# Sandwich of two attentions and a top-2 MoE on one core: experts' parameters resident in SBUF, routing prepared two blocks ahead, eight row buffers, four accumulators

## The edit

The parameters of all eight experts are loaded once, during the routing, into one tile of SBUF. ScalarE and VectorE read the tile's expert number into a register and slice that tile by it; VectorE copies the down weights of the expert to a small buffer from which TensorE reads. The row buffers become eight. In the routing the moments and the root of block n+2 come ahead of the scatter of block n, and two of the four small GpSimd operations of the root go to VectorE, merged with a third. In the combination both additions and the shift are VectorE's, GpSimd does the root and the addition of `x1`, the loads have three buffers (the first 128 columns of the row buffers, whose rows are 132 wide) and the accumulators are four.

```diff
-        rows = [sb(f"rows{i}", [P, QT, ROW]) for i in range(4)]
-        params = [sb(f"params{i}", [P, PARAMS]) for i in range(3)]
+        rows = [sb(f"rows{i}", [P, QT, ROW]) for i in range(8)]
+        params = sb("params", [P, EXPERTS * PARAMS])
+        w_down = [sb(f"w_down{i}", [P, HC, D]) for i in range(3)]
-        y0 = [sb(f"y0_{i}", [P, QT, D]) for i in range(2)]
-        y1 = [sb(f"y1_{i}", [P, QT, D]) for i in range(2)]
-        acc = [sb(f"acc{i}", [P, QT, D]) for i in range(2)]
+        y0, y1 = [r[:, :, 0:D] for r in rows[0:3]], [r[:, :, 0:D] for r in rows[3:6]]
+        acc = [sb(f"acc{i}", [P, QT, D]) for i in range(4)]
...
         @block.sync
+            for x in range(EXPERTS):
+                sp.dma_start(params[:, PARAMS * x:PARAMS * (x + 1)], t["expert_params"][x]).then_inc(params_loaded, 16)
...
             for i in range(TILES):
                 row = sp.value_load(tile_row[0:1, i:i + 1], ...)
-                wait(sp, returned[i % 4], 16 * QT * (i // 4))
-                sp.dma_start(rows[i % 4][:, :, :], tile_rows(row)).then_inc(rows_loaded[i % 4], 16)
-                x = sp.value_load(tile_expert[0:1, i:i + 1], min_val=0, max_val=EXPERTS - 1)
-                wait(sp, w_split, i - 2)
-                wait(sp, down_made, i - 2)
-                sp.dma_start(params[i % 3][:, :], t["expert_params"][x]).then_inc(params_loaded[i % 3], 16)
+                wait(sp, returned[i % 8], 16 * QT * (i // 8))
+                sp.dma_start(rows[i % 8][:, :, :], tile_rows(row)).then_inc(rows_loaded[i % 8], 16)
...
             for n in range(BATCH):
-                wait(sp, second_added, n - 1)
+                wait(sp, second_added, n - 2)
...
-                if n > 1:
-                    sp.wait_ge(out_ready, n - 1)
-                    sp.dma_start(tokens(t["out"], n - 2), acc[n % 2][:, :, :]).then_inc(out_stored[n % 2], 16)
+                if n > 2:
+                    sp.wait_ge(out_ready, n - 2)
+                    sp.dma_start(tokens(t["out"], n - 3), acc[(n - 3) % 4][:, :, :]).then_inc(out_stored[(n - 3) % 4], 16)
...
         @block.tensor
             def down(i):
                 pe.wait_ge(hidden_made, HC * (i + 1))
                 wait(pe, down_taken, i - 1)
-                w = params[i % 3][:, 2 * HIDDEN:].rearrange("p (c d) -> p c d", c=HC)
+                pe.wait_ge(w_copied, i + 1)
+                w = w_down[i % 3]
...
         @block.scalar
             def upper(i):
-                act.wait_ge(params_loaded[i % 3], 16 * (i // 3 + 1))
+                first = act.value_load(tile_expert[0:1, i:i + 1], min_val=0, max_val=EXPERTS - 1) * PARAMS
                 wait(act, up_made, HC * (i - 1))
-                nc.scalar.activation(w_parts[i % 2][:, HI, :].bitcast(F32R), params[i % 3][:, 0:2 * HIDDEN], ACT.Copy)\
+                nc.scalar.activation(w_parts[i % 2][:, HI, :].bitcast(F32R), params[:, bass.ds(first, 2 * HIDDEN)],
...
         @block.vector
             def moments(n):
...
+                nc.vector.tensor_tensor(square[:, :], mom[:, :, 0], mom[:, :, 0], ALU.mult).then_inc(squared, 1)
+                dve.wait_ge(squared, n + 1)
+                wait(dve, rooted, n - 1)
+                nc.vector.scalar_tensor_tensor(out=mean_square[n % 2][:, :], in0=square[:, :], scalar=RMS_EPS,
+                                               in1=mom[:, :, 1], op0=ALU.add, op1=ALU.add).then_inc(mean_ready, 1)
...
             def normalise(n):
-                dve.wait_ge(rms_chain, 4 * (n + 1))
+                dve.wait_ge(rooted, n + 1)
                 wait(dve, scattered[n % 2], 16 * PICKS * QT * (n // 2))
...
             moments(0)
+            moments(1)
             normalise(0)
             for n in range(BATCH):
                 exponents(n)
-                if n + 1 < BATCH:
-                    moments(n + 1)
+                if n + 2 < BATCH:
+                    moments(n + 2)
...
             def lower_parts(i):
                 dve.wait_ge(w_upper, i + 1)
                 wait(dve, up_made, HC * (i - 1))
-                nc.vector.tensor_tensor(w_parts[i % 2][:, LO, :].bitcast(F32R), params[i % 3][:, 0:2 * HIDDEN],
+                first = dve.value_load(tile_expert[0:1, i:i + 1], min_val=0, max_val=EXPERTS - 1) * PARAMS
+                nc.vector.tensor_tensor(w_parts[i % 2][:, LO, :].bitcast(F32R), params[:, bass.ds(first, 2 * HIDDEN)],
                                         w_parts[i % 2][:, HI, :], ALU.subtract).then_inc(w_split, 1)
+                wait(dve, down_made, i - 2)
+                nc.vector.tensor_copy(w_down[i % 3][:, :, :].rearrange("p c d -> p (c d)"),
+                                      params[:, bass.ds(first + 2 * HIDDEN, HC * D)]).then_inc(w_copied, 1)
...
             def sum_up(n):
+                dve.wait_ge(y0_loaded[n % 3], 16 * (n // 3 + 1))
+                wait(dve, out_stored[n % 4], 16 * (n // 4))
+                nc.vector.tensor_tensor(acc[n % 4][:, :, :], h_all[:, n, :, :], y0[n % 3][:, :, :], ALU.add)\
+                  .then_inc(first_added, 1)
                 dve.wait_ge(first_added, n + 1)
-                dve.wait_ge(y1_loaded[n % 2], 16 * (n // 2 + 1))
-                nc.vector.tensor_tensor(acc[n % 2][:, :, :], acc[n % 2][:, :, :], y1[n % 2][:, :, :], ALU.add)\
+                dve.wait_ge(y1_loaded[n % 3], 16 * (n // 3 + 1))
+                nc.vector.tensor_tensor(acc[n % 4][:, :, :], acc[n % 4][:, :, :], y1[n % 3][:, :, :], ALU.add)\
                   .then_inc(second_added, 1)
...
+            def shift(n):
+                dve.wait_ge(out_rstd, n + 1)
                 wait(dve, out_normed, n - 1)
+                nc.vector.scalar_tensor_tensor(out=shift2[n % 2][:, :], in0=mom2[n % 2][:, :, 0], scalar=-1.0,
+                                               in1=rstd2[n % 2][:, :], op0=ALU.mult, op1=ALU.mult).then_inc(out_shift, 1)
...
         @block.gpsimd
             def root(n):
-                k = 4 * n
-                pool.wait_ge(prep_dve, 2 * (n + 1))
-                wait(pool, picked0, n - 1)
-                wait(pool, picked1, n - 1)
-                nc.gpsimd.tensor_tensor(square[:, :], mom[:, :, 0], mom[:, :, 0], ALU.mult).then_inc(rms_chain, 1)
...
+                pool.wait_ge(mean_ready, n + 1)
+                wait(pool, picked0, n - 2)
+                wait(pool, picked1, n - 2)
+                nc.gpsimd.tensor_tensor(rms[n % 3][:, :], mean_square[n % 2][:, :], half[:, :], ALU.pow).then_inc(rooted, 1)
...
             root(0)
+            root(1)
             for n in range(BATCH):
-                if n + 1 < BATCH:
-                    root(n + 1)
+                if n + 2 < BATCH:
+                    root(n + 2)
                 scatter(n)
...
+            def close(n):
+                pool.wait_ge(out_normed, n + 1)
+                pool.wait_ge(x1_loaded, 16 * BATCH)
+                nc.gpsimd.tensor_tensor(acc[n % 4][:, :, :], acc[n % 4][:, :, :], x1_all[:, n, :, :], ALU.add)\
+                  .then_inc(out_ready, 1)
+
             for n in range(BATCH):
+                pool.wait_ge(out_moments, n + 1)
+                nc.gpsimd.tensor_scalar(small2[n % 2][:, :], mom2[n % 2][:, :, 1], LN_EPS, None, ALU.add)\
+                  .then_inc(out_small, 1)
+                pool.wait_ge(out_small, n + 1)
                 wait(pool, out_normed, n - 1)
+                nc.gpsimd.tensor_tensor(rstd2[n % 2][:, :], small2[n % 2][:, :], half[:, :], ALU.pow).then_inc(out_rstd, 1)
+                if n > 0:
+                    close(n - 1)
+            close(BATCH - 1)
```

More of the change, by code:

```diff
@@ L997, in experts_program @@
         square = sb("square", [P, QT])
-        rms = [sb(f"h_rms{i}", [P, QT]) for i in range(2)]
+        mean_square = [sb(f"mean_square{i}", [P, QT]) for i in range(2)]
+        rms = [sb(f"h_rms{i}", [P, QT]) for i in range(3)]
         picked = [[sb(f"picked{i}_{k}", [P, QT, ROW]) for k in range(PICKS)] for i in range(2)]
@@ L1048, in experts_program @@
         small2 = [sb(f"out_small{i}", [P, QT]) for i in range(2)]
+        shift2 = [sb(f"out_shift{i}", [P, QT]) for i in range(2)]
         rstd2 = [sb(f"out_rstd{i}", [P, QT]) for i in range(2)]
@@ L1065, in experts_program @@
         prep_dve = sem("prep_dve")
-        rms_chain = sem("rms_chain")
+        squared, mean_ready, rooted = sem("squared"), sem("mean_ready"), sem("rooted")
         picked0, picked1 = sem("picked0"), sem("picked1")
@@ L1075, in experts_program @@
         filled = sem("filled")
-        rows_loaded = [sem(f"rows_loaded{i}") for i in range(4)]
-        params_loaded = [sem(f"params_loaded{i}") for i in range(3)]
+        rows_loaded = [sem(f"rows_loaded{i}") for i in range(8)]
+        params_loaded = sem("params_loaded")
         turned, h_upper, h_split = sem("turned"), sem("h_upper"), sem("h_split")
-        w_upper, w_split = sem("w_upper"), sem("w_split")
+        w_upper, w_split, w_copied = sem("w_upper"), sem("w_split"), sem("w_copied")
         gate_made, gate_taken = sem("gate_made"), sem("gate_taken")
```

(135 more changed lines are left out.)

## The program it belongs to

```python
def _moe(x, w_router, wg, wu, wd):          # x is rmsnorm(h) * g2, 8 experts, hidden 384
    logits = xf @ w_router
    probs = softmax(logits)
    topw, topi = top_k(probs, 2)
    topw = topw / sum(topw)
    combine = sum(one_hot(topi, 8) * topw[..., None], axis=1)
    g = silu(einsum('td,xdh->txh', xf, wg))
    u = einsum('td,xdh->txh', xf, wu)
    eo = einsum('txh,xhd->txd', g * u, wd)
    return einsum('txd,tx->td', eo, combine)

y = h + _moe(rmsnorm(h, g2), ...)
out = x1 + layernorm(y)
```

## Where the time went without the edit

| What | us |
|---|---|
| time, median of 3 runs | 2893.49 (2886.65 to 2893.83) |
| profiled execution: its own time / its span | 2879.59 / 2877.8 |
| attentions, up to the start of `experts_program` | 2088 |
| last scatter of the routing landed | at 2408.1 |
| first product of the experts / last product ended | at 2417.8 / at 2761.1 |
| last scatter back landed | at 2773.8 |
| end of the span | 2877.8 |

### Profiler output for the unedited kernel

How to read it: one execution, slowest core, us unless ns; L and a number is a source line. 1 busy time by engine, 2 the same in 40 slices (tenths; PEclk the granted TensorE clock), 3 DMA queues, 4 the chain that set the end, 5 groups by cost and what they waited for, 6 DMA issues and landing times. The chain is left out here.

```text
span 2877.8 us, 60395 instructions
## 1 busy us (share of the span) xinstructions
PE 2040.1 (71%) x15467; PEld 894.6 (31%) x15467; DVE 1778.5 (62%) x6149; ACT 1534.6 (53%) x2969; POOL 1245.7 (43%) x2130
## 2 busy tenths in 40 slices
PE   3888888888888888887788878888811114888830
PEld 1233223322222223222222222222211113777730
DVE  3788778777778787676666766766433333444433
ACT  1687777777777777665555655655511112333322
POOL 1355444444444454443333433433235553444445
PEclk9999999999999999889877988987755556999975
DMA  4344344444434443234322342343030003444433
GB/s 112 94 118 115 102 103 124 106 113 101 113 101 116 106 109 78 64 76 93 68 63 64 88 84 64 74 88 69 14 106 30 31 30 115 137 142 144 138 101 117
DMA packets 238590, 266.81 MB, mean 93 GB/s; under 512 B 22247, under 2 KB 200249, under 8 KB 238073
## 3 DMA queue, kind: packets, MB, share of 16 engines
q1 hardware_dynamic: 229144, 244.09, 33.1%
q0 software_dynamic: 9088, 18.89, 1.9%
HBM read 149.24 MB, written 115.20 MB: 92 GB/s over the span
## 5 line engine op out<-in xcount | busy, mean ns | idle before, releaser
L615 ACT ACTIVATE probs<-score_b 128x640 f32<-128x640 f32 (+4 forms) x2048 | 1114.1, 568 | 640.9 <-PE score_b L470 357.6
L742 DVE CUSTOM_DVE_ANT_0 junk<-score_a,decay 128x512 bf16<-128x512 f32 x1024 | 683.7, 686 | 230.4 <-PE score_a L447 218.1
L447 PE MATMUL score_a<-near 48*128 48x512 bf16 (+3 forms) x1552 | 567.6, 379 | 236.8 <-DVE maxima L742 156.2
L488 PE MATMUL heads_sum<-probs,values 128*9 128x256 f32 (+3 forms) x6144 | 562.9, 472 | 0.1
L447 PEld LDWEIGHTS score_a<-near 48*128 48x128 bf16 x1552 | 146.1, 95 | 793.2 <-DVE maxima L742 557.9
L742 DVE CUSTOM_DVE_ANT_0 junk<-score_a,causal 128x128 bf16<-128x128 f32 (+3 forms) x528 | 252.3, 488 | 197.2 <-PE score_a L447 173.7
L470 PE MATMUL score_b<-near 51*128 51x512 bf16 (+3 forms) x1024 | 310.6, 344 | 82.1 <-ACT probs L615 78.5
L868 POOL TENSOR_SCALAR_AFFINE_SELECT probs<-probs 128x512 f32<-128x512 f32 x256 | 163.1, 637 | 436.9 <-ACT probs L615 436.5
L861 POOL TENSOR_SCALAR_AFFINE_SELECT probs<-probs 128x512 f32<-128x512 f32 x256 | 175.7, 686 | 370.8 <-ACT probs L615 370.7
L464 PE MATMUL score_b<-near 51*128 51x128 bf16 (+3 forms) x1024 | 306.9, 309 | 2.3 <-ACT probs L615 1.4
L466 PE MATMUL score_b<-far 51*128 51x512 bf16 (+3 forms) x1024 | 295.8, 303 | 0.0
(11 more groups left out here) (201 smaller groups left out, 3241.9 us busy)
## 6 DMA issues: line engine op xcount, KB each, us to landing
near<-split_terms SPq DMA_DIRECT2D x128, 384.0 KB, 7.9
split_terms<-parts SPq DMA_DIRECT2D x96, 384.0 KB, 2.9
split_terms<-parts SPq DMA_DIRECT2D x96, 256.0 KB, 3.1
far<-split_terms SPq DMA_DIRECT2D x256, 96.0 KB, 2.4
params<-in_expert_params SPq DMA_DIRECT2D x39, 576.0 KB, 4.7
split_terms<-parts SPq DMA_DIRECT2D x96, 128.0 KB, 3.2
rows<-gathered_rows SPq DMA_DIRECT2D x39, 264.0 KB, 2.7
x_in<-in_x SPq DMA_DIRECT2D x32, 256.0 KB, 3.0
```

The source lines that it names most:

```text
L447: nc.tensor.matmul(ps[:, 0:keys], head_rows(par, Q_UP, h, TERM_ROWS)[:, P * qt:P * (qt + 1)], head_rows(par, K_DOWN, h, TERM_ROWS)[:, 0:ke ...
L488: last = nc.tensor.matmul(heads_sum[32 * j:32 * j + HD + 1, first:end], values[par][:, kt, HEADS_PER_GROUP * g + j, :], probs[:, slot, at: ...
L615: nc.scalar.activation(probs[:, u, 0:wide], score_b[u % 2][:, first:first + wide], ACT.Exp).then_inc(b_exped, 1)
L742: nc.vector.tensor_tensor_reduce(out=junk[:, u % 4, 0:keys], in0=ps[:, 0:keys], in1=table, scale=1.0, scalar=NEG, op0=op, op1=ALU.max, acc ...
```

## Forecast, written ahead of the run

The prediction took each of three stages as bound by a loop between engines: routing 7, experts 57 plus 3 for the first tile, combination 25, together 92 us less than 2893.5, giving 2801 us, between 2776 and 2830.

## Measured

Run time went down by 3.0%.

| What | before | after |
|---|---|---|
| time, median, us | 2892.09 (2886.65 to 2893.83, 4 runs) | 2805.94 (2793.31 to 2815.17, 4 runs) |
| ratio to before | 1 | 0.9702, 95% interval 0.9662 to 0.9743 |
| profiled execution: its own time / its span | 2879.59 / 2877.8 | 2815.17 / 2813.4 |

What follows compares the result with a forecast made beforehand.

Steps and rivals of the forecast that it cites:

- Experts: Experts' stage: eight row buffers end the wait for rows, TensorE sets the pace, 39 x 7.28 = 284 us, 59 us less.
- the first tile: Start of the experts: the first tile no longer waits for parameters, 3 us less.
- the cold start: Experts: a few us are lost to a cold start.
- VectorE's added work: Experts: a register read and a copy, together about 1 us by estimate, fit inside VectorE's idle time.
- a clock granted at half under uninterrupted work: Experts: TensorE at half speed, 14.6 us per tile, kernel about 3085 us; a slower kernel had chance 0.02.
- Routing: Routing stage: normalising waits for the scatter to land instead of the root; 7 us less in the sum.
- the gain per block: Routing: 0.6 us less per block, 10 us in 16 blocks.
- The price put on the 4.7 MB of parameters: Routing: parameters crossing the first scatters cost perhaps 3 us.
- Combination: Combination stage: a block falls from 6.1 us to 4.5 with latencies, 25 us less in all.
- the loads set the pace: Combination: after the change, loads landing in pieces of 512 bytes instead of 2 KB limit each block.
- The estimate behind that step: Combination: 50 ns per piece of 512 bytes, so a block needs about 4 us of all DMA engines.

## Looking back

### Why the prediction was right in its number and wrong in one of its steps

The forecast was 2801 us between 2776 and 2830; measured were 2805.94 us. The main cause is shown: the experts' stage was held by a loop over four row buffers (down product, scatter back, reload of the same buffer, turn), and eight buffers took it away. That edit alone, made to the kernel before, shortened the stage by 59.4 us of the whole change's 65.0 and brought 2833.89 us against 2904.41 on the same chip. The whole change with only the four row buffers of before, so with resident parameters alone in this stage, shortened it by only 16.7 us. The two add up to more than 65.0 because they overlap: both loosen the same loop, and with eight buffers TensorE is busy without a gap.

- Experts, forecast 60 us less with TensorE setting the pace at 7.28 us per tile. Right. Measured were 7.27 us per tile, and the stage became 65.0 us shorter. The 3 us forecast for the first tile, which no longer waits for parameters, came too: TensorE's idle time before the first gate product fell from 4.66 to 1.56 us, and it stayed at 4.53 with eight buffers alone. Of the 5 us on top, 2.7 were misread before the forecast: the down product of before that ended at 2761.1 us was the last but one. The profile has the last two as one row of 48 products, 5.52 us long from 2758.30, so the last ended at 2763.8 and a tile of before took 8.87 us and not 8.80. About 1.3 more are the cold start, put at 2 us: the 39 tiles of after took 284.6 us against 283.9 at 7.28 each. VectorE's added work, a register read of some 0.5 us (0.30 and 0.19 us on its sequencer) and a copy of 0.35 us, was put at 1 us and stayed in idle time. The forecast's risk, a clock granted at half under uninterrupted work, did not come: over 220 us the granted clock was 1.00, the level of 2.4 GHz.
- Routing, forecast 7 us less; measured 2.5. The mechanism is the one forecast: normalising a block is no longer released by the root, but by the landed scatter of the block two before, 2.40 us after the start of the last scatter instead of 2.95. The mis-sized term is the gain per block, 10 us in all. A steady block fell from 18.87 to 18.37 us on average, 0.5 instead of 0.6, and only in 13 of the steps between blocks, some 6 us in all. The price put on the 4.7 MB of parameters, 3 us, was about right: the scatters of the first block landed after 5.3 to 7.4 us, where 2.3 is usual (before, beside the load of 1848 KB alone, 2.3 to 6.5 with a median of 3.2), and the second block came 22.4 us after the first instead of 18.9, 3.4 us late. No run made the change to the routing, or the early load, alone; both are read from the traces.
- Combination, forecast 25 us less because "the loads set the pace" in pieces of 512 bytes, at 4.5 us per block; measured 17.2 less, at 4.65 us per block. This step failed. That the number of a block was close was luck, since the reason was wrong. With the pieces made whole (2 KB) a block stayed at 4.65 us and the stage at 88.0 us against 89.0. With GpSimd's addition of x1 left out a block fell to 3.59 us and the stage to 71.8 us. What paced the block was a loop between GpSimd and VectorE, root, shift, statistics, in which VectorE's shift of 128x4 elements took 1.22 us instead of 0.16 because GpSimd's 128x512 addition had started 0.06 us ahead of it. The forecast had no term for work of VectorE and GpSimd that starts together. The hold goes the other way round on the same loop as well: GpSimd's root took 1.45 us inside VectorE's second addition, where it had taken 1.04 in all 16 blocks before the change, and no run took that away. Nor does a run tell how much of the 17.2 us the four accumulators gave and how much the moved additions; in the chain of waits, the store that frees an accumulator stood with 2.0 us in 14 of the 16 blocks of before and in no steady block of after.
- The estimate behind that step was off too. It put a piece of 512 bytes at 50 ns of a DMA engine, and a block at about 4 us of all 16. In 50 us of the combination they were busy for 0.56 of the time, which is 2.6 us per block. The queue's 12939 packets there took 34.5 ns on average; a packet of 2 KB took 86 ns with the pieces made whole, and with some 1240 packets of that size from the stores taken out, about 29 ns are left for a piece of 512 bytes (an estimate from the two traces' DMA shares). A load of 256 KB landed in 3.3 us at the median in pieces of 512 bytes and in 2.9 in pieces of 2 KB. The Trainium skill, "DMA: Bandwidth & Descriptors", Specifications, puts the smallest transfer at line rate at 512 bytes. The traces agree only in part: by the same estimate such a piece moved 18 bytes per ns and engine, and a piece of 2 KB 24.
- The last 6 us that the combination did not give back lie at its ends. 16 blocks at 1.4 to 1.5 us less are about 23 us, but the changed kernel has more blocks under way at once: the last block began 16.3 us before the end of the span (2797.10 to 2813.4) where it was 10.7 (2867.15 to 2877.8). The forecast had no term for filling and draining.

The total came out close because the experts gave 5 us more than forecast, and routing and combination together 12 us less, against a total of 92: misses of opposite sign, and so in part luck.

### What to carry to other kernels

An engine that waits a lot is not the cause until taking its wait away moves the end: the page of before put 177.8 us of ScalarE's idle time on parameter loads, and with eight row buffers and nothing else changed such waits still stood at 29 of 30 tiles while TensorE was busy for 219.69 of 220 us. Count the buffers along the whole life of the data, from the load through the scatter back that frees them, and compare that with the number of tiles in between. When work is moved between VectorE and GpSimd, put the two timelines side by side and look at which pairs will start together: a tiny operation on the critical loop can be held for the whole length of a large one that is off it. Here GpSimd's addition of x1 is that large one; moving it to where no VectorE instruction of the loop starts was not tried.

### What the runs showed of the hardware

- A VectorE instruction with two inputs in SBUF, 128x4 float32, took 1.22 us when a GpSimd addition of 128x512 had started 0.06 us ahead of it (15 of 15 times), and 0.16 us in the one block, and in the run, without that addition. The Trainium skill, "SBUF — State Buffer", Who interferes with whom, says that such an instruction contends with a GpSimd instruction that reads SBUF and that whoever issues first keeps the shared ports for its whole length. The trace agrees: the shift ends at 2758.84 us, the addition at 2758.81.
- It goes the other way round as well: GpSimd's root of 128x4 elements took 1.45 us when it started inside VectorE's addition of 128x512, and 1.04 us in the last block, where no such addition ran. The small addition ahead of the root took 0.57 and 0.23 us in the same way. Together that is 0.75 us more per block on the loop:

```profile
2797.80 0.69 DVE L1495 TENSOR_TENSOR acc<-acc,rows 128x512 f32<-128x512 f32 x1
2797.93 1.45 POOL L1580 TENSOR_TENSOR out_rstd<-out_small,half 128x4 f32<-128x4 f32 x1
...
2802.23 1.04 POOL L1580 TENSOR_TENSOR out_rstd<-out_small,half 128x4 f32<-128x4 f32 x1
```

- Reading a table entry from SBUF into a register of VectorE took 0.30 us and the multiplication behind it 0.19 us, per tile.
- Parameter loads of 576 KB beside the scatters of GpSimd lengthened their landing from 2.3 to 2.8 us at the median in the experts, and to between 5.3 and 7.4 us where eight such loads followed each other during the routing, right behind a load of 1848 KB. Beside the 1848 KB alone, in the kernel before, it was 2.3 to 6.5 us with a median of 3.2.
